# A graph network's last gather: one group's second half of products moved one place forward

**Trace summary.** The page is one execution under the profiler, slowest core; times in us unless marked ns, Lnnn a source line. Parts: engine busy times, 40 slices in busy tenths (PEclk is TensorE's granted clock), DMA queues, the critical chain, the costliest instruction groups (busy, mean ns, idle before and its releaser), DMA issues.

```text
span 2703.4 us, 32310 instructions
## 1 busy us (share of the span) xinstructions
PE 2036.7 (75%) x10914; PEld 1304.4 (48%) x10968; DVE 1597.5 (59%) x2941; ACT 555.4 (21%) x1121; POOL 1504.9 (56%) x1487
## 2 busy tenths in 40 slices
PE   4999355547753989897999999978997527667556
PEld 3555243435322878443444444435886315445445
DVE  8793666663356778115588887856023546565654
ACT  1344133332124433321111111111011011111100
POOL 0145677777775433127677777710011777777763
PEclk9999555557876999898999999988998558777778
DMA  4335566674536989127778888723343334444452
GB/s 129 119 145 178 173 164 165 165 190 138 152 117 167 332 287 315 47 95 229 235 243 250 247 252 252 246 73 129 100 125 102 101 105 142 136 152 137 144 138 84
DMA packets 244436, 452.89 MB, mean 168 GB/s; under 512 B 117901, under 2 KB 148117, under 8 KB 237490
## 3 DMA queue, kind: packets, MB, share of 16 engines
q0 software_dynamic: 88016, 283.11, 35.0%
q1 hardware_dynamic: 62494, 109.50, 12.0%
q10 hardware_dynamic: 93764, 58.28, 7.2%
HBM read 357.41 MB, written 93.43 MB: 167 GB/s over the span
## 4 chain that ended last, share of the span: by engine, by line
PE 21%; POOL 12%; DMA 9%; DVE 7%; issue 6%; DVEq 1%; ACT 0%; SPq 0%; POOLq 0%; ACTq 0%
POOL G L825 12%; PE ps_o L1448 7%; PE ps_o L1467 5%; DMA G<-table_hp,idx 4%; DMA G<-table,idx 4%; PE ps_T L1467 2%; DVE acc L1833 2%; PE ps_o L1404 2%; DVE acc L1827 2%; PE ps_T L1431 1%; PE ps_o L1526 1%; PE ps_o L1580 1%; DMA wreg<-adj_ranked 1%; DVE acc L1868 1%; DVE H L2251 1%
## 5 line engine op out<-in xcount | busy, mean ns | idle before, releaser
L825 POOL DMA_INDIRECT G<-table,idx x832 | 841.4, 1011 | 258.9 <-issue 211.4
L1833 DVE TENSOR_TENSOR acc<-acc,G 128x256 f32 (+1 forms) x832 | 464.6, 558 | 338.9 <-DMA G<-table,idx 167.0
L825 POOL DMA_INDIRECT G<-table_hp,idx x416 | 428.5, 1030 | 141.7 <-issue 85.0
L1448 PE MATMUL ps_o<-x,wreg 128*128 128x512 bf16 x1832 | 408.2, 381 | 9.3 <-DVE x L2108 4.0
L1827 DVE SCALAR_TENSOR_TENSOR acc<-G,wt,acc 128x256 f32 x416 | 201.6, 485 | 211.2 <-DMA G<-table,idx 162.9
L1448 PEld LDWEIGHTS ps_o<-x,wreg 128*128 128x128 bf16 x1875 | 184.2, 98 | 238.5 <-issue 19.6
L1467 PE MATMUL ps_o<-acc,G 128*128 128x256 bf16 x1700 | 264.3, 273 | 0.0
L757 POOL DMA_INDIRECT table<-H,node_of x25 | 24.0, 959 | 299.9 <-ACT H L1163 297.1
L1311 PE MATMUL ps_o<-wreg 128*128 128x100 bf16 x588 | 117.8, 370 | 81.7 <-DVE wreg L1944 81.7
L1258 PE MATMUL ps_o<-wreg,tile_T 128*128 128x512 f32 x400 | 178.5, 597 | 0.0
L1467 PEld LDWEIGHTS ps_o<-acc,G 128*128 128x128 bf16 x1700 | 166.9, 98 | 19.9
(11 more groups left out here) (305 smaller groups left out, 3038.9 us busy)
## 6 DMA issues: line engine op xcount, KB each, us to landing
table<-G ACTq DMA_DIRECT2D x25, 1024.0 KB, 3.9
wreg<-adj_ranked SPq DMA_DIRECT2D x60, 384.0 KB, 4.8
G<-table,idx POOLq DMA_INDIRECT x832, 2.8
G<-adj_ranked SPq DMA_DIRECT2D x26, 416.0 KB, 3.1
G<-adj_ranked SPq DMA_DIRECT2D x28, 384.0 KB, 3.1
adj<-wreg ACTq DMA_DIRECT2D x13, 800.0 KB, 5.4
adj_ranked<-G SPq DMA_DIRECT2D x25, 416.0 KB, 6.6
wreg<-adj_ranked SPq DMA_DIRECT2D x24, 416.0 KB, 5.9
```

The lines of the kernel that those rows point to most:

```text
L825: po.indirect_dma_start(out=gathered(width, h, u), out_offset=None, in_=table, in_offset=bass.IndirectOffsetOnAxis(ap=idx[:, kind, r:r + 1 ...
L1448: mm = pe.matmul(sum_bank(j, t)[:, :], piece_of(m, n, z - a)[:, b, (t - a) * P:(t - a + 1) * P], set_part(SETS[j][n - 1 - b], k), start=b ...
L1833: return ve.tensor_tensor(view[:, t, :], view[:, t, :], row, ALU.max if kind == "max" else ALU.add)
```

**Old kernel.**

- time, median of 3: 2704.62 us (2699.31 to 2705.27)
- the profiled execution's own time: 2705.32 us
- its span: 2703.4 us
- PE busy: 2036.7 us (75%)
- DVE busy: 1597.5 us (59%)
- ACT busy: 555.4 us (21%)
- POOL busy: 1504.9 us (56%)
- granted TensorE clock, mean: 0.832

**Reference program.**

```python
# layer L2
h = relu(layernorm(x))
y = h @ weight                                  # 256 x 256
msgs = edge_weight[:, None] * y[src]
x = x + relu(segment_sum(msgs, dst, N))
# layer L3
h = relu(layernorm(x))
feat_n = h * (max(out_deg, 1) ** -0.5)[:, None]
agg_h = segment_sum(feat_n[src], dst, N)
agg_e = segment_sum(edge_attr, dst, N)
rst = concat([agg_h, agg_e], 1) @ weight        # 320 x 256
x = x + relu(rst * (max(in_deg, 1) ** -0.5)[:, None] + bias)
```

**Modification.** On TensorE the second half of the last full group (tiles q = 16 to 19) comes after tile 21's `multiplied`, not after tile 22's; VectorE's `group_sums` of its two halves come at hooks (23, 1) and (25, 0), not at (24, 0) and (25, 1). Tile 22's `third_part` and tile 23's `first_rest` and `third_part` get rounds of their own within the last 12 rounds; ScalarE's `second6(23)` goes ahead of tile 24's work. The first-half block of tile 24 gets a fifth buffer in `wreg` and is loaded before all groups, not after the gather; the buffers in `wreg` start lower to make room. After the gather, tile 24's `moments` and `scales` come within the sums of the group of three, and its `first_rest` and `third_part` at their end.

```diff
@@ -334,11 +334,12 @@
         def group_of(p):
 
             return next(j for j, g in enumerate(GROUPS) if p in g)
-        last_block = [wreg[:, KH * HID + b * HW // 2:KH * HID + (b + 1) * HW // 2].bitcast(BF16) for b in range(NB)]
-        end_block = [G[:, :, :].rearrange("p b f -> p (b f)").bitcast(BF16)[:, b * HW:(b + 1) * HW] for b in range(4)]
+        LAST_AT = KD * D + 3 * D
+        last_block = [wreg[:, LAST_AT + b * HW // 2:LAST_AT + (b + 1) * HW // 2].bitcast(BF16) for b in range(NB + 1)]
+        end_block = [G[:, :, :].rearrange("p b f -> p (b f)").bitcast(BF16)[:, b * HW:(b + 1) * HW] for b in range(3)]
         SUMS5 = (len(GROUPS) - 2) * T
         assert GROUPS[-2] == range(T - 5, T - 2) and GROUPS[-1] == range(T - 2, T)
-        assert UPPER + RING * 3 * D // 2 <= 9600 and KH * HID + NB * HW // 2 <= 3 * KH * HID
+        assert UPPER + RING * 3 * D // 2 <= 9600 and LAST_AT + (NB + 1) * HW // 2 <= 3 * KH * HID
 
         def dense_out(t):
 
@@ -658,6 +659,8 @@
                 t = tile_at(q)
                 sp.dma_start(to[:, 0:(z - a) * P], adj_ranked[hb][t * P:(t + 1) * P, :]).then_inc(s, 16)
 
+            sp.wait_ge(kept, 32)
+            block_to(last_block[NB], kept, T - 1, 0)
             for j, group in enumerate(GROUPS[:-2]):
                 for hb, (a, z) in enumerate(HALVES):
                     for b, q in enumerate(group):
@@ -673,8 +676,6 @@
                 uses[b] += 1
 
             sp.wait_ge(acc_done, 3 * PER_PASS)
-            sp.wait_ge(kept, 32)
-            block_to(end_block[3], kept, T - 1, 0)
             for b in range(3):
                 sp.wait_ge(ranked[b], 16 * uses[b])
                 block_to(end_block[b], ranked[b], T - 5 + b, 1)
@@ -1202,7 +1203,7 @@
                 act.wait_ge(ln_ready, 2 + TI + T + q)
                 act.activation(H[:, t, 0:D], x[:, t, :], ACT.Relu, bias=nmr[:, t:t + 1], scale=rstd[:, t:t + 1])\
                     .then_inc(S["rows"], 1)
-                if q:
+                if 0 < q < T - 1:
                     second6(q - 1)
                 act.wait_ge(S["turned"], q + 1)
                 act.activation(tile_T[:, q % 2, 0:D], ps_m[:, 0:D], ACT.Copy).then_inc(S["lhs"], 1)
@@ -1214,9 +1215,12 @@
 
             summed_turned(0)
             for q in range(T):
+                if q == T - 1:
+                    second6(q - 1)
+                    summed_turned(q)
                 root6(q)
                 rows6(q)
-                if q + 1 < T:
+                if q + 1 < T - 1:
                     summed_turned(q + 1)
             second6(T - 1)
 
@@ -1564,7 +1568,7 @@
                 for j, g in enumerate(GROUPS[:-1]):
                     if q == g[-1] + 1:
                         group(j, 0)
-                    if q == g[-1] + 3 and j < len(GROUPS) - 2:
+                    if q == g[-1] + (3 if j < len(GROUPS) - 3 else 2) and j < len(GROUPS) - 2:
                         group(j, 1)
                 if q == T - 2:
                     summed(T - 1)
@@ -1584,7 +1588,7 @@
             pe.wait_ge(S["part3"], T)
             pe.wait_ge(ranked[3], 16 * (uses[3] + 1))
             pe.wait_ge(kept, 48)
-            end(0, SUMS5, [(T - 2, last_block[3]), (T - 1, end_block[3])])
+            end(0, SUMS5, [(T - 2, last_block[3]), (T - 1, last_block[NB])])
             for b in range(3):
                 pe.wait_ge(ranked[b], 16 * (uses[b] + 1))
             pe.wait_ge(ranked[3], 16 * (uses[3] + 2))
@@ -2262,7 +2266,7 @@
                 if (i, h) == (1, 0):
                     attribute_rows(range(16, T))
                 if h:
-                    if 0 <= i - 3:
+                    if 0 <= i - 3 < T - 3:
                         third_part(i - 3)
                 else:
                     if 0 <= i - 2:
@@ -2270,15 +2274,22 @@
                     if 0 <= i - 3:
                         first_rest(i - 3)
                 for j, group in enumerate(GROUPS):
-                    if (i, h) == (group[-1] + 5, 0):
+                    late = j == len(GROUPS) - 3
+                    if (i, h) == ((group[-1] + 4, 1) if late else (group[-1] + 5, 0)):
                         group_sums(j, 0)
-                    if (i, h) == (group[-1] + 6, 1) and j < len(GROUPS) - 2:
+                    if (i, h) == ((group[-1] + 6, 0) if late else (group[-1] + 6, 1)) and j < len(GROUPS) - 2:
                         group_sums(j, 1)
             def moments_at(r):
 
                 for q in range(T - 1):
                     if r == ready_at(q) + 4:
                         moments(q)
+                if r == ROUNDS - 12:
+                    third_part(T - 3)
+                if r == ROUNDS - 8:
+                    first_rest(T - 2)
+                if r == ROUNDS - 4:
+                    third_part(T - 2)
             rounds(5, D, "weighted", turns=RI, hook=beside_gather, each_round=moments_at)
 
             def last_tile(t):
@@ -2286,15 +2297,13 @@
                 ve.wait_ge(S6["made"], SUMS5 + HALF_T + t + 1)
                 ve.scalar_tensor_tensor(out=acc256[:, t, :], in0=H[:, t, D:2 * D], scalar=0.0, in1=x[:, t, :],
                                         op0=ALU.max, op1=ALU.add).then_inc(S6["out"], 1)
-            moments(T - 1)
-            first_rest(T - 2)
-            scales(T - 1)
-            third_part(T - 2)
 
             def last_parts(t):
-                if t == 4:
+                if t == 5:
+                    moments(T - 1)
+                    scales(T - 1)
+                if t == HALF_T - 1:
                     first_rest(T - 1)
-                if t == 6:
                     third_part(T - 1)
             group_sums(len(GROUPS) - 2, 0, last_parts)
             ve.wait_ge(S6["made"], SUMS5 + HALF_T)
```

**Estimate beforehand.** The bound was taken as a relay between TensorE, block loads and the last gather's rounds on VectorE. The next group's first half ending about 2639.5 instead of 2649.7 takes 10 us off the tail: 2695 us, range 2689 to 2702.

**Outcome.** The edit hardly moved the run time (-0.44%).

The changed kernel takes 2693.05 us (median of 9 runs, 2689.73 to 2696.99) against 2703.7 us (2698.81 to 2706.32) for the kernel before: ratio 0.9956, 95% interval 0.9948 to 0.9965, so 10.65 us less between the medians (the ratios here and below are not the quotients of the two medians). The profiled execution's span is 2695.0 us, 8.4 us less than before's; its last full group starts 1.5 us later than before's (2560.86 against 2559.38 us), so the stretch that the change touches is 9.9 us shorter.

What follows compares the result with a forecast made beforehand.

Steps and rivals of the forecast that it cites:

- It can't start at once: On TensorE, the moved second half waits for its own blocks, loaded only after the first half ends at 2577.0; landing near 2588 us.
- Not all of that arrives: Second half ends 17.5 us earlier, but small chains queue on TensorE and VectorE waits until about 2611; 10 us off the tail.
- Fifth buffer and tile 23's early split, perhaps 1 us: These parts of the change move work that was already hidden, perhaps worth 1 us.
- The strongest way to the other side: Second-half loads land late beside the gather, VectorE stalls 20 us, gather runs out of buffers: about 2707 us; slower given 0.08.

**Why the prediction was right.**

The forecast was 2695 us, between 2689 and 2702; the change took 2693.05 us, and 10.65 us less than before where 10 were forecast.

- **The main cause is the block load of the group of three.** In the kernel before, TensorE waited 10.43 us for an 11.13 us load with nothing else to do, and the whole tail hung on that wait. Two runs show that the load is it. The kernel before, unmoved but with three spare buffers that let these blocks come early, took 2686.71 us against 2701.1 us. The changed kernel with this one load held back until after the gather took 2707.23 us against 2701.34 us: all gain lost, though the products came as early. From the start of the group of three (source tiles 20 to 22) to the end, eight profiles show 67.5 to 69.6 us, whatever else was changed.
- **The move carries most of the gain.** With the second half of the last full group moved forward, its two sums with it and nothing else changed, the kernel took 2694.99 us against 2701.34 us; with tile 22's early split as well, 2689.13 us. The change without the move took 2703.0 us against the same 2701.34 us.
- **"It can't start at once":** right, with some luck in the sizes. The forecast let the second half wait for its own blocks, which it took to land 11.1 us after the first half's end, near 2588 us. TensorE waited 5.54 us for them and began at 2589.36 us. They landed 10.0 us after the first half's end here, and 7.3 to 7.8 us after it in three other profiles with the move, so 11.1 us was too long. The products took 18.0 us and not 17.0, which made up for it: TensorE began them at its lower clock and left it later than before (48 matmuls in 7.49 us, 6.73 before; the granted clock was 0.82 from 2592 to 2596.7 us, against 0.99 from 2608 to 2612 us before).
- **"Not all of that arrives":** right. The forecast let the second half end 17.5 us earlier, and the group of three start only about 10 us earlier. The second half ended 15.3 us earlier (2607.33 against 2622.58), and the group of three started 9.3 us earlier. VectorE waited 9.55 us for tile 23's first product behind those products, until 2613.05 us where 2611 was forecast. Tile 22's split was done at 2625.45 us, forecast 2624.5, and the last round was folded in at 2634.4 us, forecast 2634.
- **The group of three** was forecast at 14.85 us to 2639.5 and took 15.7 us to 2641.2, as TensorE began it at its lower clock (granted 0.50). The 4.00 us wait for the split is not what lowered it: the granted clock was 0.50 from 2612 us on, while TensorE had little to do (the row below; the clock is its third number from the end). The profiled execution was 1.5 us late before any of this; less that, each stage was met within 2 us.

```profile
2612.00:2616.00 4.00, 1.01 (x3) 0.29 (x1) 2.38 (x7) 0.20 (x1) 3.09 (x4) 0.50 1.03 318
```

- **"Fifth buffer and tile 23's early split, perhaps 1 us":** not borne out. The tail from the group of three on is no shorter with them (69.5 us against 68.6 before), the kernel with them and without the move took 2703.0 us against 2701.34 us, and the move with tile 22's early split alone took 2689.13 us against 2701.34 us, as much as the whole change. Whether they are worth a few tenths of a us is open.
- **The strongest way to the other side,** a 20 us stall that would starve the gather of buffers, did not come: VectorE stalled 9.55 us, and GpSimd went on issuing a round every 1.25 us through it. Sixteen row buffers are 20 us of rounds at that rate, twice the stall.

**What to carry to other kernels.**

Look in the chain of waits for a transfer that stands alone between two blocks of work, and ask what released its issue: here the last use of four shared buffers. One may move the work that frees the buffers forward, or give the transfer buffers of its own. Here the change gained 10.65 us, the move with nothing but tile 22's early split 12.2 us, and three spare buffers, with the order of products left alone, 14.4 us, each against its own runs of before; the intervals of the three ratios overlap, so that one way is better than the other is not shown. Their prices differ: the buffers need room for three blocks, while the move queues small, urgent products behind 18 us of bulk, and VectorE waited 9.55 us for one of them. Before an engine's bulk work is moved forward, list the short chains that it then stands in front of and who waits for them.

**What the runs showed of the hardware.**

- Beside a block load the gather's rounds take longer. In the kernel before, the round issued at 2578.02 us, with four blocks on the way, took 8.56 us; those issued from 2589 to 2600 us, with no block load beside them, took 2.7 to 3.1 us. The Trainium skill's page "DMA: Bandwidth & Descriptors", section "Queues, rings and completion order", says that each DMA engine takes turns between the queues that have work for it; these rows agree.

```profile
2578.02 8.56 DMA G<-table,idx
```

- The third block (416 KB) of the group of three took 11.13, 9.54 and 7.9 us beside the gather's last rounds, in three runs with the load in its old place; 6.4 to 6.7 us beside earlier rounds, in the changed kernel and the two kernels with the move; and 6.04 us after the gather. So a wait for such a load is not constant. The last rounds are slow by themselves: with the load held back until after the gather, the last round still took 6.84 us, where rounds issued from 2585 to 2597 us took 2.7 to 3.0 us. Why is open.

```profile
2620.21 6.84 DMA G<-table,idx
```

- After the 10.43 us wait TensorE's granted clock was 0.50, its 1.2 GHz level, for at least 2.7 us, and 36 matmuls took 6.01 us; with the blocks there in time and no gap over 0.5 us ahead it was 1.00, 2.4 GHz, and they took 3.93 us, so the wait cost 2.1 us beyond its own length. A shorter wait did not cost less: in the changed kernel the same 36 matmuls took 6.88 us after 4.00 us, as the clock was low already. The Trainium skill's page "TensorE: Matmul & The Clock Gate", section "What's actually happening", says that the array's clock is lowered by default and released by activity; these rows agree.
